# An order of its own for each engine, placed from traced lengths, in a six-stage transformer kernel

## What was changed

The table of slots gives way to a list placement, made when the program is built. Every step of every engine is entered with the steps that it needs and a priority, which is near its old slot number (scores and maxima three slots earlier, transposes nine). `run` then places all steps in modelled time: each engine takes, among the steps whose needs are placed, the one of lowest priority of those that can start within 0.2 us of the first that can. The modelled lengths are those that `length` lists. Each engine gets a list of its own from this, and its program follows that list in order. A `ps_j` bank is given to a job when it is placed, the one that comes free first, and places of the `qk` ring go in the order in which the query and key jobs are placed. The output projection WO becomes two or four steps of PE, between which other steps can stand (not jobs that need the bank that it holds); the second part of the VectorE maximum (N) and the first eviction of V in sa1 become steps of their own; the modulation products run as eight jobs in `ps_j` rather than as one block in `ps_o`, with their weights in other places of SBUF. The instructions of the attention, the projections and the evictions themselves are unchanged.

```diff
--- before.py
+++ after.py
-EARLY_CHUNKS = 4
+QK = 8
+PATIENCE = 0.2
...
-            for q in range(st.NQ):
-                self.at(o + 4 * q, "S", t, q)
-                for j in range(4):
-                    self.at(o + 4 * q + j, "M", t, 4 * q + j)
-                    self.at(o + 4 * q + j // 2 * 2 + 1, "E", t, 4 * q + j)
-                    self.at(o + 4 * q + j + 1, "H", t, 4 * q + j)
...
+JOBS = ("LNT", "CT", "CP", "Q", "K", "V", "OT", "F1", "WO", "MOD")
+MODS = 8
...
+def length(eng, what, st, i):
+    att = st.att
+    rope, cross = att and st.rope, att and st.cross
+    return {
+        "SP": lambda: {"LD": 0.5, "WL": 1.0, "ST": 0.4, "H": 1.26},
+        "PE": lambda: {"LNT": 0.5, "CT": 0.3, "CP": 0.65, "Q": 1.35, "K": 0.65 if cross and not rope else 1.35,
+                       "V": 0.65 if cross and not rope else 1.35, "OT": 0.3, "F1": 1.35, "MOD": 1.7,
+                       "WO": 1.35 if rope or not att else 0.7, "S": {64: (2.0, 3.4), 16: (1.0, 1.7)}[st.DH][cross]
+                       if att else 0, "AV": (0.5 if cross else 0.95) if rope else 1.5},
+        "DVE": lambda: {"W": 1.4, "LN": 1.3, "LX": 1.1, "CN": 0.6, "CX": 0.5, "LNT_out": 0.7, "CT_out": 0.6,
+                        "CP_out": 0.45, "Q_out": 1.4, "K_out": 1.4, "V_raw": 0.85,
+                        "V_out": 1.5 if att and st.vbias else 0.7 if rope else 0.45, "M": 0.68, "N": 0.2,
+                        "NO": 0.7 if rope else 0.8, "OT_out": 0.42, "F1_out": 0.75, "WO_out": 0.7,
+                        "MOD_out": 0.5, "COEF": 0.9},
+        "ACT": lambda: {"W": 1.07, "LNT_out": 1.85, "CT_out": 1.5, "CP_out": 1.15, "Q_out": 0.95,
+                        "K_out": 1.7 if cross else 2.4, "V_out": 0.85 if att and st.vbias else 0.6 if rope else 0.45,
+                        "E": 1.4 if cross else 0.85, "H": 0.63, "OT_out": 0.4, "F1_out": 1.6},
+        "POOL": lambda: {"LN": 1.0, "CN": 0.75, "XB": 1.3, "Q_out": 1.46, "K_out": 1.46, "H": 1.16},
+    }[eng]()[what]
+LANDS = {"LD": 2.6, "WL": 4.0, "ST": 2.2, "H": 2.0}
...
+        for i in range(MODS):
+            self.add("PE", "MOD", self.t[0], i, -4 + 2 * i, ("SP", "WL", stages[0], 6))
+            self.add("DVE", "MOD_out", self.t[0], i, -4 + 2 * i, ("PE", "MOD", self.t[0], i))
+        for i in range(1, 5):
+            self.add("DVE", "COEF", self.t[0], i, 14, *[("DVE", "MOD_out", self.t[0], k) for k in range(MODS)])
+        for t in self.t:
+            self.place(t, t.st.base + t.b * t.st.SLOTS)
+        self.run()
+        self.count()
...
+    def add(self, eng, what, t, i, prio, *after):
+        key = (eng, what, t, i)
+        before = self.last.get((eng, what))
+        self.last[eng, what] = key
+        self.steps[key] = (prio, [x for x in after if x] + [before] * (before is not None))
...
+            ready = []
+            qk = "POOL" if st.rope else "ACT"
+            for q in range(st.NQ):
+                n, s0 = o + 4 * q, self.set_at[G, 4 * q]
+                self.add("PE", "S", t, q, n - 3, (qk, "Q_out", t, st.groups(q)[-1] if st.rope else 0),
+                         (qk, "K_out", t, q if st.rope else 0),
+                         *[("ACT", "E") + self.sets[s] for s in range(max(0, s0 - 4), s0)])
+                for j in range(4):
+                    s, i = s0 + j, 4 * q + j
+                    self.add("DVE", "M", t, i, n + j - 3, ("PE", "S", t, q))
+                    if s % 2:
+                        self.add("DVE", "N", t, i, n + j - 3, ("DVE", "M", t, i))
+                for j in range(4):
+                    s, i = s0 + j, 4 * q + j
+                    self.add("ACT", "E", t, i, n + j - 3, ("DVE", "N", t, i | 1),
+                             ("POOL", "H") + self.sets[s - 3] if s >= 3 else None)
+                    self.add("ACT", "H", t, i, n + j, ("ACT", "E", t, i),
+                             ("SP", "H") + self.sets[s - 4] if s >= 4 else None)
+                    self.add("POOL", "H", t, i, n + j, ("ACT", "H", t, i))
+                    self.add("SP", "H", t, i, n + j - 9, ("POOL", "H", t, i),
+                             ("PE", "AV") + self.set_read[s - 8] if s >= 8 else None)
+                for i, (tile, units) in enumerate(st.products(q)):
+                    at, k = n + 4 + lead["AV"] + i, self.tile_at[G, tile]
+                    need = 0 if not st.rope else (max(h_ for _j, _u, h_, _tt in units) // 8 + 1) * st.KT - 1
+                    self.add("PE", "AV", t, (q, i), at, out("V", need),
+                             *[("SP", "H", t, 4 * q + j) for j in range(4)],
+                             ("DVE", "NO") + self.tiles[k - 2] if k >= 2 else None)
...
+        for part in range(self.parts(st)):
+            self.add("PE", "WO", t, part, last + 1, w8, *ready)
+        self.add("DVE", "WO_out", t, 0, last + 2, ("PE", "WO", t, self.parts(st) - 1), ("POOL", "XB", t, 0))
+        self.add("SP", "ST", t, 0, last + 2, ("DVE", "WO_out", t, 0))
...
+    def run(self):
+        order = {eng: [] for eng in ("SP", "PE", "DVE", "ACT", "POOL")}
+        clock = dict.fromkeys(order, 0.0)
+        done, issued, waiting, users = {}, {}, {}, {}
+        heads = {eng: [] for eng in order}
+        for key, (prio, after) in self.steps.items():
+            assert all(x in self.steps for x in after), (key[:2], [x[:2] for x in after if x not in self.steps])
+            waiting[key] = len(set(after))
+            for x in set(after):
+                users.setdefault(x, []).append(key)
+            if not after:
+                heads[key[0]].append(key)
+        held, self.bank, self.bank_before = [None, None], {}, {}
+        self.qk_at, self.qk_of, ropes = {}, [], []
+        self.slot_last = {}
+        for t, q in self.quads:
+            for (what, G, i), e in self.pairs(t, q):
+                self.slot_last[what, G, i, e] = (t, q)
+        def start(key):
+            eng, what, t, i = key
+            at = 0.0
+            for x in self.steps[key][1]:
+                at = max(at, issued[x] if x[0] == eng == "SP" and x[1] == what else done[x] + (0.0 if x[0] == eng else 0.15))
+            if eng == "PE" and what in JOBS and not (what == "WO" and i):
+                free = [0.0 if h is None else done[h] + 0.15 if h in done else None for h in held]
+                free = [f for f in free if f is not None]
+                if not free:
+                    return None
+                at = max(at, min(free))
+                own = lambda x: x in done or x == key or (x[1] in (what, what + "_raw", what + "_out") and x[2] is t
+                                                          and all(own(y) for y in self.steps[x][1]))
+                if not own(self.evicted(what, t, i)):
+                    return None
+                if what in ("Q", "K"):
+                    for n in range(len(self.qk_of), len(self.qk_of) + (2 if what == "K" and t.st.vbias else 1)):
+                        r = self.slot_last.get(self.qk_of[n - QK]) if n >= QK else None
+                        if r and ("PE", "S") + r not in done:
+                            return None
+            if what in ("Q_out", "K_out") and eng == self.made_by(what[0], t, i)[0]:
+                for e in range(2 if what == "K_out" and t.st.vbias else 1):
+                    n = self.qk_at[what[0], t.G, i] + e - QK
+                    r = self.slot_last.get(self.qk_of[n]) if n >= 0 else None
+                    if r:
+                        at = max(at, done["PE", "S", r[0], r[1]] + 0.15)
+            if eng == "DVE" and what in ("Q_out", "K_out") and len(ropes) >= 2:
+                w, t_, i_ = ropes[-2]
+                if ("POOL", w, t_, i_) not in done:
+                    return None
+                at = max(at, done["POOL", w, t_, i_] + 0.15)
+            return at
+        left = len(self.steps)
+        while left:
+            best = None
+            for eng in order:
+                found = []
+                for key in heads[eng]:
+                    at = start(key)
+                    if at is not None:
+                        found.append((max(at, clock[eng]), self.steps[key][0], key))
+                if found:
+                    first = min(f[0] for f in found) + PATIENCE
+                    pick = min((f for f in found if f[0] <= first), key=lambda f: (f[1], f[0]))
+                    if best is None or pick[0] < best[0]:
+                        best = pick
+            assert best, [(eng, [k[1:2] + (k[2].G if isinstance(k[2], Batch) else -1, k[3]) for k in heads[eng]][:6])
+                          for eng in order]
+            at, _prio, key = best
+            eng, what, t, i = key
+            end = at + length(eng, what, t if isinstance(t, Stage) else t.st, i)
+            clock[eng], issued[key], done[key] = end, end, end + (LANDS[what] if eng == "SP" else 0)
+            order[eng].append((what, t, i))
+            heads[eng].remove(key)
+            left -= 1
+            if eng == "PE" and what in JOBS and not (what == "WO" and i):
```

(170 more changed lines are left out.)

278 lines of the change are left out of this document (228 added, 50 removed).

## The program it belongs to

```python
# block 0: head size 64, rotary positions, feed-forward with exact gelu
x = attn(adaln1(x), adaln1(x)) + x                  # sa0: 256 keys
x = attn(adaln1(x), ln(context)) + x                # ca0: 120 keys
x = gelu(adaln2(x) @ w1 + b1) @ w2 + b2 + x         # ff0
# block 1: head size 16, no rotary positions
x = x + attend(q, k, v of mod(ln(x))) @ W_proj      # sa1: 256 keys
ctx = text @ W_ctx
x = x + attend(mod(ln(x)) @ W_q, ctx) @ W_out       # ca1: 120 keys
x = x + gelu(mod(ln(x)) @ fc1) @ fc2                # ff1
# attention: softmax(q k^T / sqrt(head size)) v, heads side by side, then the output projection
```

## Baseline

| | |
|---|---|
| time, median of 3 | 1871.05 us (1867.3 to 1874.35) |
| the profiled execution: time, span | 1866.26 us, 1864.5 us |
| mean granted TensorE clock | 0.768 |
| PE, PEld busy | 65%, 49% |
| DVE, ACT, POOL busy | 47%, 47%, 38% |
| chain that ended last | PE 41%, ACT 21%, DVE 19%, issue 10%, DMA 4% |

### One profiled run, no edit

The page is one execution under the profiler, slowest core; times in us unless marked ns, Lnnn a source line. Parts: engine busy times, 40 slices in busy tenths (PEclk is TensorE's granted clock), DMA queues, the critical chain, the costliest instruction groups (busy, mean ns, idle before and its releaser), DMA issues.

```text
span 1864.5 us, 34805 instructions
## 1 busy us (share of the span) xinstructions
PE 1211.9 (65%) x13248; PEld 921.5 (49%) x13248; DVE 877.7 (47%) x2020; ACT 869.1 (47%) x2195; POOL 707.2 (38%) x798
## 2 busy tenths in 40 slices
PE   3777767766777776657567887455545465555688
PEld 3555545544554554445446776343434344444467
DVE  2665555554655543544444454444434444333443
ACT  2344344443434432333233555565555666565554
POOL 1554444544554432323323122444444443333311
PEclk7888788888887856877777999566666666666699
DMA  5344434433443322222224112565655655445410
GB/s 195 51 78 80 82 80 73 85 76 74 84 85 71 71 43 59 48 46 49 57 47 74 55 48 52 107 114 111 110 103 107 113 101 105 100 95 91 96 40 24
DMA packets 445686, 148.31 MB, mean 80 GB/s; under 512 B 408848, under 2 KB 442960, under 8 KB 445520
## 3 DMA queue, kind: packets, MB, share of 16 engines
q1 hardware_dynamic: 445520, 146.08, 39.0%
HBM read 32.77 MB, written 12.58 MB: 24 GB/s over the span
## 4 chain that ended last, share of the span: by engine, by line
PE 41%; ACT 21%; DVE 19%; issue 10%; DMA 4%; POOL 2%; SPq 2%; ACTq 0%; DVEq 0%; POOLq 0%
PE ps_j L1084 17%; ACT prob L802 10%; PE ps_j L1286 9%; DVE rawmax L1020 6%; PE ps_s L1218 5%; PE ps_s L1235 4%; PE ps_o L1258 4%; ACT phl L811 3%; DVE osb L1037 2%; POOL phl L659 2%; DVE negmax L1025 1%; DVE oT L1047 1%; ACT t L835 1%; ACT oT L821 1%; DVE xhat L921 1%
## 5 line engine op out<-in xcount | busy, mean ns | idle before, releaser
L659 POOL TENSOR_TENSOR phl<-prob,phl 128x512 f16<-128x512 f32 (+1 forms) x384 | 435.0, 1142 | 756.3 <-ACT phl L811 755.7
L802 ACT ACTIVATE prob<-ps_s,negmax 128x256 f32<-128x256 f32 (+1 forms) x1024 | 337.4, 427 | 630.8 <-DVE negmax L1025 630.1
L1084 PE MATMUL ps_j<-hT,wsplit 128*128 128x256 f16 x2208 | 366.1, 337 | 154.1 <-DVE oT L1047 84.6
L1084 PEld LDWEIGHTS ps_j<-hT,wsplit 128*128 128x128 f16 x2208 | 253.8, 119 | 257.8 <-DVE oT L1047 95.8
L1020 DVE TENSOR_REDUCE rawmax<-ps_s 128x2 f32<-128x512 f32 (+1 forms) x384 | 254.9, 670 | 246.5 <-PE ps_s L1235 184.0
L811 ACT ACTIVATE phl<-prob 128x512 f16<-128x512 f32 (+1 forms) x384 | 237.7, 644 | 0.0
L1258 PE MATMUL ps_o<-vaug,probT 128*128 128x65 f16 (+3 forms) x4608 | 178.7, 189 | 42.9 <-DMA probT<-phl 42.8
L1258 PEld LDWEIGHTS ps_o<-vaug,probT 128*128 128x128 f16 (+1 forms) x4608 | 169.7, 103 | 73.1 <-DMA probT<-phl 45.8
L1286 PE MATMUL ps_j<-wsplit,oT 128*128 128x256 f16 x1344 | 180.7, 301 | 28.7 <-DVE oT L1047 27.5
L1268 PE MATMUL ps_j<-ident,osb 128*128 128x128 f32 x320 | 81.4, 344 | 169.0 <-DVE osb L1037 74.8
L1286 PEld LDWEIGHTS ps_j<-wsplit,oT 128*128 128x128 f16 x1344 | 142.3, 107 | 59.8 <-DVE oT L1047 30.7
(11 more groups left out here) (107 smaller groups left out, 1474.4 us busy)
## 6 DMA issues: line engine op xcount, KB each, us to landing
probT<-phl SPq DMA_TRANSPOSE x384, 3.1
x_after_sa<-yt SPq DMA_DIRECT2D x16, 256.0 KB, 2.5
xt<-x_after_sa SPq DMA_DIRECT2D x16, 256.0 KB, 3.0
x_after_ca<-yt SPq DMA_DIRECT2D x16, 256.0 KB, 2.4
xt<-x_after_ca SPq DMA_DIRECT2D x16, 256.0 KB, 2.7
xt<-in_x SPq DMA_DIRECT2D x8, 256.0 KB, 3.1
wload<-in_L_xcond_sa_wkv SPq DMA_DIRECT2D x4, 512.0 KB, 3.8
x_after_ff<-yt SPq DMA_DIRECT2D x8, 256.0 KB, 2.1
```

The costliest lines, as they stand in the source:

```text
L659: g.tensor_tensor(view(phl[s % NPH][:, LO, :]), prob[s % NE][:, 0:st.UN * st.NK].rearrange("p (u n) -> p u n", u=st.UN), view(phl[s % NPH] ...
L802: last = a.activation(prob[s % NE][:, c], ps_s[i % 4][:, c], ACT.Exp, bias=negmax[s // 2 % 2][:, s % 2, u:u + 1])
L1084: last = te.matmul(ps_out, lhsT(a_, k, r), rhs(b_, k, r), start=(n == 0), stop=(n == len(todo) - 1))
```

## Expected

No engine is full; steps stand in order behind unready ones. Savings of 78 and 39 us (sa0), 79 (sa1), 38 (ca0) and about 15 (rest) sum to 249 us: 1871 becomes 1622 us, between 1490 and 1770.

## Timing with the edit

The edit saved 26.5% of the run time.

The changed kernel takes 1374.85 us (median of 4, 1371.23 to 1381.09) against 1871.92 us: ratio 0.735, interval 0.732 to 0.738. The same computation is done 497 us sooner, twice what was forecast.

A forecast was written before the change was run, and what follows sets the result against it.

The forecast's parts named there:

- No engine is full, and the rest is steps standing behind a step that is not ready: Whole kernel: steps wait in order behind unready ones, such as projections behind evictions (116 us) and sa1 scores behind exponentials (113 us).
- In sa0 half of TensorE's idle 156 us is recovered, 78 us: First block's self-attention: TensorE idles 28% of 556 us, which is 156 us; half of it, 78 us, is saved.
- The clock in sa0 goes from 0.83 to 0.92, 39 us: First block's self-attention: TensorE's clock rises from 0.83 to about 0.92 on its busy part, saving 39 us more.
- In ca0 a third of TensorE's idle time is recovered, 38 us: First block's cross-attention: a third of the idle 34% of 340 us is saved, 38 us.
- In sa1 ScalarE goes from 57% to 72%, 79 us, and the DMA share to 0.73: Second block's self-attention: busier ScalarE cuts the batch period from 48.4 to 38.5 us, 79 us in 8 batches; DMA near 0.73.
- The start, ca1 and the feed-forward give about 15 us: Kernel start, second block's cross-attention and the feed-forward: about 15 us saved together.
- The lists hold only if steps last as modelled; otherwise the kernel is slower, 1935 us: Both self-attentions: late steps stall every engine, 1 us lost in each of 64 quads, 1935 us; slower given 0.05.

## Looking back

### Why the prediction had the direction and not the size

Below, sa0, ca0 and the first feed-forward stage belong to the first block, sa1, ca1 and the second to the second; sa is self-attention, ca cross-attention. A bank is one of two PSUM accumulators that TensorE's projections and transposes share; an eviction copies one out, the high half by ScalarE and then the low half by VectorE.

**The main cause.** The kernel was held by the order in its lists, and the gain is that each engine's list is placed by when its steps can start. With every list in the order of priorities alone, and all other parts of the change kept, it took 1954.1 us (one execution), against 1374.9 us with each list placed by when steps can start and 1871.9 us before. With TensorE's list alone in that order it took 1461.5 us, with ScalarE's as well 1789.8 us: of the 579 us between the ends, 87 came with TensorE's list, 328 with ScalarE's on top of it, 164 with the last three. The largest share is ScalarE's list; the shares hold for this sequence of binding. TensorE's wait for banks that hold a transposed output tile went with it: 42.8 us with all lists placed, 74.4 with TensorE's bound, 160.3 with ScalarE's as well. The order by priorities is not the old order, though: with ScalarE's list bound its exponentials also waited 235.2 us for GpSimd, a wait of under 1 us before the change. That the old order held the kernel in the same place is read from its trace. In the kernel before, ScalarE stood 630 us at exponentials whose maximum was late, and evictions of 0.40 us stood behind them while TensorE waited for the bank; after, ScalarE stands 156 us there. VectorE's wait for ScalarE's half of those evictions fell from 206.5 to 18.7 us, TensorE's for the evicted bank from 276.8 to 42.8 us.

The Trainium skill, page "PSUM — Partial Sum Buffer", section "Engine vs sequencer instructions", says that the queues of ScalarE, VectorE and GpSimd are strict FIFO (first in, first out). The trace agrees: in one quad of sa0 before, a transposed tile lay ready at 290.73 us and its eviction of 0.40 us began at 294.47, behind four exponentials and a high half.

Point by point:

- *No engine is full, and the rest is steps standing behind a step that is not ready.* Right: with lists that do not look at readiness the kernel took 1954.1 us. But the forecast counted 116 us of TensorE's wait for evicted banks, that of one kind of projection, where all jobs together waited 276.8 us, and it did not ask what made the evictions late, ScalarE's list.
- *In sa0 half of TensorE's idle 156 us is recovered, 78 us.* This step failed. From store to store its idle time fell from 163.9 to 50.5 us, 113 us or 69%. Half was a guess: nothing was named that would keep the other half. After, TensorE is busy 87% and VectorE 83% of sa0, so the stage came near to its two busiest engines; VectorE's work there, 302 us before and 310 after, could have been read before as a floor for the 556 us.
- *The clock in sa0 goes from 0.83 to 0.92, 39 us.* Too small: it reached 0.98, and TensorE's busy time there fell from 392.6 to 323.8 us, 69 us. In one quad (the scores and products of four attention sets) idle time and clock go together: before, after a pause of 3.15 us, 12 projection matmuls took 2.74 us, at a granted clock of 0.50, the lower of its two levels (1.2 and 2.4 GHz); after, with no pause ahead of them, 24 of the same took 2.79 us at 1.00, the upper.
- *In ca0 a third of TensorE's idle time is recovered, 38 us.* This step failed, the largest miss of a single stage: 122.1 us were saved. Idle time went from 110.0 to 28.4 us, 74%, and busy time from 229.5 to 189.0 us at a clock of 0.95 instead of 0.77. No clock gain had been counted there at all.
- *In sa1 ScalarE goes from 57% to 72%, 79 us, and the DMA share to 0.73.* Right: 85.3 us, ScalarE 76%, DMA share 0.73. This was the one stage that was sized by the busiest engine's share. That the share would stop at 72% was a choice all the same, as no run shows a limit at a DMA share of 0.73, so the closeness is partly luck.
- *The start, ca1 and the feed-forward give about 15 us.* They gave 37.7 + 36.0 + 8.2 + 20.3 = 102 us. This step failed by leaving out what the trace showed: at the start TensorE stood 14 us for the modulation weights and then spent 14 us on their products in one block; after, these stand in eight pieces between projections and scores. How much of the start's 37.7 us this gave stays open: with all lists in the order of priorities the eight pieces were there too, but TensorE stood 35.6 us for the first normalised rows, and the first store came at 166.7 us, later than the 159.4 of the kernel before. In ca1 ScalarE's share went from 59% to 80%, as in sa1.
- *The lists hold only if steps last as modelled; otherwise the kernel is slower, 1935 us.* It did not happen. With one length of 0.95 us for every step of the compute engines in place of the traced ones the kernel took 1451.3 us: wrong lengths cost 76 us, not the gain.

From store to store 492 us were saved where 249 were forecast. Of the 243 us between, 65 are those of sa0, 84 of ca0, 87 of the start, ca1 and the feed-forward, and 6 of sa1: the mechanism was right, and the terms taken as fractions of TensorE's idle time, or put at nearly nothing, were too small.

Two other parts of the change bear little of it. With the two accumulator banks taken in turn, as before, it took 1378.9 us, and with the output projection in one piece 1383.2 us; both intervals overlap that of the whole change. The Trainium skill, page "Perfetto Trace Analysis", section "Optimization Strategy", says that a gap that repeats on the engine that should be saturated can mean too few SBUF or PSUM buffers. The repeating 3.15 us at a bank looked like that, but here the same two banks, taken in turn, were enough once the eviction came at once; no run gave the kernel a third bank.

What stays open: ScalarE's list bound by itself was not tried, nor the old order with only ScalarE's list changed. How much the earlier priorities of the scores add to the placement by readiness was not tried either.

### To carry to other kernels

When several engines with fixed lists share few buffers and none is full, look for a short release step (an eviction, a copy out) that stands in its list behind a long step whose input is late, and place each engine's list by when its steps can start; rough lengths already give most of it, here 421 of 497 us. Size such a change from the busiest engine's work in each stage, at the clock that it would then have, and not by a fraction of one engine's idle time: here the busiest engine ended at 76 to 87% of each attention stage. Look at the clock stage by stage: TensorE's busy time fell by 128 us with no matmul removed, 109 us of it in sa0 and ca0 and only 4 in sa1.

### What the runs showed of the hardware

TensorE's granted clock did not come back in every stage that lost idle time. In sa0 it went from 0.82 to 0.98 as the idle time fell from 163.9 to 50.5 us, in ca0 from 0.77 to 0.95 as it fell from 110.0 to 28.4; in sa1 it went only from 0.63 to 0.67, though the idle time fell from 183.3 to 102.0. Transposing transfers held up under the denser order: 384 of them landed in 3.3 us (median) instead of 3.1, with the DMA share in sa1 at 0.73 instead of 0.59, though TensorE's wait for them rose from 42.8 to 63.0 us. As the last two stages now overlap, ScalarE loads its function table eight times instead of four (five of the eight between 1249.1 and 1276.1 us), 1.28 us each, so 4 x 1.28 = 5 us more. Its groups of the kernel after:

```profile
...
L1084 ACT ACT_TABLE_LOAD x4 | 5.1, 1283 | 0.1
...
L1046 ACT ACT_TABLE_LOAD x3 | 3.8, 1283 | 0.1
...
L941 ACT ACT_TABLE_LOAD x1 | 1.3, 1283 | 0.8 <-PEq L1560 0.8
...
```
